# Every engine's steps put in another order in a two-layer transformer kernel

## What was changed

The five lists in `ORDERS` get a new order, found by a search on durations taken from a trace. The steps are the same ones, and so are buffers and the rules by which each step waits; the counts follow the lists. The numbers of steps between two uses of a unit change with them. The diff, cut to layer 0 and to the first lines of layer 1:

```diff
@@ -108,71 +108,67 @@
 
 ORDERS = {
     "sp": """
-        IDX:0 LUT XL:0 XL:1 LOAD:qk0 IDX:1 MASKS LOAD:qkv1 LOAD:v0 IDX:2 LOAD:wo0 IDX:3 STK:0:0 STK:0:1 STK:0:2 STK:0:3
-        NM:0:0 NM:0:1 STK:1:0 STK:1:1 STK:1:2 STK:1:3 LOAD:dn1_1 LOAD:dn1_0 NM:1:0 NM:1:1 LOAD:dn1_3
-        LOAD:gu1_0 LOAD:gu1_2 LOAD:gu1_5 LOAD:gu1_1 LOAD:wo1 LOAD:dn1_2 ROPE LOAD:gu1_6 LOAD:gu1_3 LOAD:gu1_4
-        LOAD:dn1_5 LOAD:dn1_4 STK:2:0 KEEP:2 STK:2:1 SPREAD:2:0 STK:2:2 STK:2:3 NM:2:0 SPREAD:2:1 NM:2:1 STK:3:0
-        SPREAD:2:2 LOAD:dn1_6 STK:3:1 STK:3:2 NM:3:0 STK:3:3 KEEP:3 SPREAD:3:0 NM:3:1 SPREAD:3:1 SPREAD:3:2 OUT:2
-        OUT:3
+        IDX:0 LUT XL:0 XL:1 MASKS LOAD:qk0 LOAD:qkv1 IDX:1 IDX:2 IDX:3 LOAD:v0 ROPE STK:0:0 STK:0:1 STK:0:2 STK:0:3
+        NM:0:0 NM:0:1 STK:1:0 STK:1:1 STK:1:2 STK:1:3 NM:1:0 NM:1:1 LOAD:dn1_1 LOAD:dn1_3 LOAD:wo0 LOAD:dn1_0 LOAD:gu1_0
+        LOAD:gu1_4 LOAD:gu1_1 LOAD:gu1_3 LOAD:gu1_2 LOAD:dn1_5 LOAD:dn1_6 LOAD:gu1_5 LOAD:dn1_2 LOAD:dn1_4 LOAD:gu1_6
+        STK:2:0 KEEP:2 STK:2:1 SPREAD:2:0 STK:2:2 STK:2:3 NM:2:0 SPREAD:2:1 NM:2:1 LOAD:wo1 SPREAD:2:2 STK:3:0 STK:3:1
+        STK:3:2 STK:3:3 NM:3:0 KEEP:3 SPREAD:3:0 SPREAD:3:1 SPREAD:3:2 NM:3:1 OUT:2 OUT:3
     """,
     "pe": """
-        WARM:5 X:0 WARM:0 WARM:11 WARM:3 QK:0 X:1 V:0 WARM:4 MAX:0:0 MAX:0:1 MXM:0:0 MXM:0:1 WARM:10 MAX:0:2 MXM:0:2
-        WARM:2 MAX:0:3 MXM:0:3 G:0:0 WARM:13 MAX:0:4 MAX:0:5 MXM:0:4 WARM:7 MXM:0:5 WARM:6 MAX:0:6 MXM:0:6 MAX:0:7
-        MXM:0:7 NM:0:0 NM:0:1 QK:1 ST:0:0 STM:0:0 G:0:1 ST:0:1 STM:0:1 ST:0:2 STM:0:2 ST:0:3 STM:0:3 PV:0:0 ST:0:4
-        STM:0:4 ST:0:5 STM:0:5 PV:0:1 ST:0:6 ST:0:7 STM:0:6 STM:0:7 PV:0:2 MAX:1:0 MXM:1:0 MAX:1:1 MXM:1:1 G:0:2
-        MAX:1:2 MAX:1:3 MXM:1:2 MXM:1:3 G:0:3 G:1:0 NM:1:0 PV:0:3 MAX:1:4 MAX:1:5 MXM:1:4 MXM:1:5 D:0:0 D:0:1 G:1:1
-        V:1 D:0:2 MAX:1:6 MAX:1:7 MXM:1:6 MXM:1:7 G:1:2 ST:1:0 STM:1:0 NM:1:1 D:0:3 ST:1:1 ST:1:2 STM:1:1 STM:1:2
-        G:1:3 TR:0 ST:1:3 PV:1:0 STM:1:3 OT:0 D:1:0 PV:1:1 ST:1:4 ST:1:5 STM:1:4 STM:1:5 G:0:4 D:1:1 G:0:5 PV:1:2
-        ST:1:6 ST:1:7 STM:1:6 STM:1:7 D:1:2 D:1:3 PROJ:0 D:0:4 D:0:5 PV:1:3 TR:1 G:1:4 OT:1 G:1:5 X:2 PROJ:1 QK:2
-        G:2:0 G:2:1 D:1:4 D:1:5 WARM:8 G:2:2 VR:2 G:2:3 G:2:4 CT:2 D:2:0 G:2:5 MAX:2:0 MXM:2:0 MAX:2:1 D:2:1 X:3
...
+        WARM:4 WARM:2 X:0 WARM:11 WARM:3 WARM:10 QK:0 X:1 WARM:6 WARM:7 V:0 WARM:0 MAX:0:0 MXM:0:0 MAX:0:1 MXM:0:1
+        MAX:0:2 MXM:0:2 WARM:5 WARM:13 MAX:0:3 MXM:0:3 MAX:0:4 MAX:0:5 MXM:0:4 MXM:0:5 G:0:0 NM:0:0 MAX:0:6 MXM:0:6
+        MAX:0:7 MXM:0:7 QK:1 G:0:1 NM:0:1 ST:0:0 STM:0:0 ST:0:1 STM:0:1 ST:0:2 STM:0:2 ST:0:3 STM:0:3 PV:0:0 ST:0:4
+        ST:0:5 STM:0:4 STM:0:5 PV:0:1 ST:0:6 STM:0:6 ST:0:7 STM:0:7 PV:0:2 MAX:1:0 MAX:1:1 MXM:1:0 MXM:1:1 PV:0:3
+        MAX:1:2 MXM:1:2 D:0:0 MAX:1:3 MXM:1:3 G:0:2 MAX:1:4 MAX:1:5 MXM:1:4 MXM:1:5 G:0:3 NM:1:0 D:0:1 MAX:1:6 MAX:1:7
+        MXM:1:6 MXM:1:7 G:1:0 V:1 NM:1:1 G:1:1 ST:1:0 ST:1:1 STM:1:0 D:0:2 STM:1:1 D:0:3 ST:1:2 ST:1:3 STM:1:2 STM:1:3
+        G:1:2 TR:0 ST:1:4 PV:1:0 STM:1:4 G:1:3 ST:1:5 ST:1:6 PV:1:1 STM:1:5 STM:1:6 D:1:0 D:1:1 ST:1:7 PV:1:2 OT:0
+        STM:1:7 G:0:4 D:1:2 G:0:5 D:1:3 PROJ:0 D:0:4 D:0:5 PV:1:3 TR:1 G:1:4 OT:1 G:1:5 X:2 PROJ:1 QK:2 D:1:4 G:2:0
+        G:2:1 D:1:5 G:2:2 WARM:8 VR:2 G:2:3 G:2:4 CT:2 D:2:0 D:2:1 D:2:2 MAX:2:0 MXM:2:0 G:2:5 X:3 MAX:2:1 MXM:2:1
...
     """,
     "act": """
-        VALUE:0:0 VALUE:0:1 VALUE:0:2 VALUE:0:3 HI:qk0 VALUE:0:4 X:0 VALUE:0:5 VALUE:0:6 VALUE:0:7 HI:v0 QK:0
-        VALUE:1:0 VALUE:1:1 VALUE:1:2 VALUE:1:3 VALUE:1:4 X:1 VALUE:1:5 V:0 WHI:0 VALUE:1:6 VALUE:1:7 VALUE:2:0
-        VALUE:2:1 VALUE:2:2 VALUE:2:3 WHI:1 HI:wo0 VALUE:2:4 NM:0:0 NM:0:1 VALUE:2:5 G:0:0 VALUE:2:6 QK:1 ST:0:0
-        VALUE:2:7 G:0:1 ST:0:1 ST:0:2 ST:0:3 PV:0:0 ST:0:4 ST:0:5 WHI:2 PV:0:1 ST:0:6 ST:0:7 H:0:0 VALUE:3:0 H:0:1
-        PV:0:2 G:0:2 VALUE:3:1 VALUE:3:2 VALUE:3:3 H:0:2 G:0:3 NM:1:0 VALUE:3:4 G:1:0 PV:0:3 VALUE:3:5 VALUE:3:6
-        G:1:1 V:1 H:0:3 H:1:0 VALUE:3:7 HI:dn1_0 ST:1:0 NM:1:1 G:1:2 ST:1:1 ST:1:2 H:1:1 WHI:3 ST:1:3 PV:1:0 OT:0
-        HI:qkv1 G:1:3 HI:dn1_1 PV:1:1 ST:1:4 H:1:2 ST:1:5 H:1:3 G:0:4 G:0:5 PV:1:2 H:0:4 ST:1:6 H:0:5 HI:gu1_0
-        HI:gu1_2 ST:1:7 PV:1:3 G:1:4 OT:1 HI:gu1_5 X:2 G:1:5 H:1:4 H:1:5 HI:gu1_1 G:2:0 G:2:1 H:2:0 ROTHI:2 G:2:2
...
+        VALUE:0:0 VALUE:0:1 VALUE:0:2 VALUE:0:3 HI:qk0 VALUE:0:4 X:0 VALUE:0:5 VALUE:0:6 VALUE:0:7 QK:0 HI:v0 X:1
+        VALUE:1:0 VALUE:1:1 VALUE:1:2 VALUE:1:3 VALUE:1:4 VALUE:1:5 WHI:0 V:0 VALUE:1:6 VALUE:1:7 VALUE:2:0 VALUE:2:1
+        G:0:0 NM:0:0 VALUE:2:2 VALUE:2:3 VALUE:2:4 VALUE:2:5 QK:1 VALUE:2:6 NM:0:1 VALUE:2:7 ST:0:0 ST:0:1 ST:0:2 G:0:1
+        ST:0:3 PV:0:0 WHI:1 ST:0:4 ST:0:5 H:0:0 PV:0:1 ST:0:6 ST:0:7 WHI:2 PV:0:2 H:0:1 VALUE:3:0 VALUE:3:1 VALUE:3:2
+        VALUE:3:3 VALUE:3:4 G:0:2 NM:1:0 G:0:3 VALUE:3:5 H:0:2 VALUE:3:6 G:1:0 VALUE:3:7 H:0:3 V:1 NM:1:1 ST:1:0 ST:1:1
+        H:1:0 G:1:1 PV:0:3 ST:1:2 ST:1:3 HI:dn1_1 H:1:1 HI:qkv1 ST:1:4 G:1:2 PV:1:0 WHI:3 G:1:3 PV:1:1 ST:1:5 H:1:2
+        ST:1:6 HI:wo0 H:1:3 ST:1:7 OT:0 G:0:4 G:0:5 H:0:4 H:0:5 HI:gu1_0 PV:1:2 PV:1:3 OT:1 G:1:4 X:2 HI:gu1_1 HI:dn1_0
+        H:1:4 HI:gu1_3 G:1:5 HI:gu1_2 H:1:5 HI:gu1_4 HI:gu1_5 G:2:0 G:2:1 ROTHI:2 H:2:0 G:2:2 HI:dn1_2 VR:2 HI:dn1_5
...
     """,
     "dve": """
-        BIT:0:0 DIFF BIT:0:1 BIT:0:2 LNS:0 BIT:0:3 LNS:1 LNN:0 SELECT:0:0 SELECT:0:1 LO:qk0 X:0 BIT:1:0 SELECT:0:2
-        SELECT:0:3 SELECT:0:4 SELECT:0:5 QK:0 SELECT:0:6 LO:v0 BIT:1:1 LNN:1 SELECT:1:0 SELECT:1:1 X:1 BIT:1:2
-        BIT:1:3 SELECT:1:2 BIT:2:0 SELECT:1:3 MAX:0:0 MAX:0:1 MAX:0:2 SELECT:1:4 SELECT:1:5 MAX:0:3 SELECT:1:6
-        MAX:0:4 MAX:0:5 MAX:0:6 MAX:0:7 BIT:2:1 SELECT:2:0 BIT:2:2 BIT:2:3 SELECT:2:1 SELECT:2:2 QK:1 SELECT:2:3
-        SELECT:2:4 BIT:3:0 SELECT:2:5 SELECT:2:6 BIT:3:1 LO:wo0 G:0:0 G:0:1 MAX:1:0 MAX:1:1 G:0:2 MAX:1:2 MAX:1:3
-        SELECT:3:0 SELECT:3:1 G:0:3 BIT:3:2 BIT:3:3 MAX:1:4 MAX:1:5 SELECT:3:2 G:1:0 SELECT:3:3 MAX:1:6 MAX:1:7
-        SELECT:3:4 G:1:1 SELECT:3:5 SELECT:3:6 TR:0 YP:0 G:1:2 OT:0 G:1:3 LO:qkv1 G:0:4 G:0:5 YP:1 YA:0 YF:0 LNS:2
...
+        BIT:0:0 DIFF BIT:0:1 BIT:0:2 BIT:0:3 LNS:0 LNS:1 SELECT:0:0 LNN:0 SELECT:0:1 LO:qk0 X:0 LNN:1 SELECT:0:2
+        SELECT:0:3 SELECT:0:4 QK:0 BIT:1:0 SELECT:0:5 LO:v0 SELECT:0:6 X:1 BIT:1:1 BIT:1:2 SELECT:1:0 SELECT:1:1 MAX:0:0
+        SELECT:1:2 SELECT:1:3 BIT:1:3 MAX:0:1 MAX:0:2 BIT:2:0 MAX:0:3 SELECT:1:4 MAX:0:4 MAX:0:5 SELECT:1:5 MAX:0:6
+        SELECT:1:6 BIT:2:1 BIT:2:2 SELECT:2:0 MAX:0:7 QK:1 SELECT:2:1 SELECT:2:2 SELECT:2:3 BIT:2:3 SELECT:2:4 G:0:0
+        SELECT:2:5 SELECT:2:6 BIT:3:0 BIT:3:1 BIT:3:2 G:0:1 MAX:1:0 BIT:3:3 MAX:1:1 MAX:1:2 MAX:1:3 SELECT:3:0 MAX:1:4
+        MAX:1:5 G:0:2 G:0:3 MAX:1:6 MAX:1:7 SELECT:3:1 G:1:0 SELECT:3:2 SELECT:3:3 SELECT:3:4 G:1:1 SELECT:3:5 TR:0
+        SELECT:3:6 YP:0 G:1:2 G:1:3 LO:qkv1 OT:0 G:0:4 LO:wo0 G:0:5 YP:1 YA:0 YF:0 LNS:2 TR:1 LNN:2 OT:1 G:1:4 X:2 G:1:5
...
     """,
     "pool": """
-        LNS:0 LNS:1 WLO:0 WLO:1 WLO:2 H:0:0 H:0:1 H:0:2 H:0:3 H:1:0 H:1:1 WLO:3 LO:dn1_0 H:1:2 H:1:3 H:0:4 H:0:5
-        LO:gu1_0 LO:gu1_2 LNS:2 LO:gu1_5 H:1:4 H:1:5 LO:gu1_1 ROT:2 H:2:0 LNS:3 H:2:1 LO:dn1_3 H:2:2 LO:gu1_3
...
+        LNS:0 LNS:1 WLO:0 WLO:1 H:0:0 WLO:2 H:0:1 H:0:2 H:0:3 H:1:0 H:1:1 WLO:3 H:1:2 H:1:3 LO:dn1_1 H:0:4 H:0:5
+        LO:gu1_0 LNS:2 LO:gu1_1 H:1:4 H:1:5 LO:gu1_2 ROT:2 LO:dn1_0 H:2:0 LO:gu1_4 H:2:1 H:2:2 LNS:3 LO:gu1_5 LO:gu1_3
...
     """,
 }
```

## What the kernel has to compute

```python
xn = layernorm(x)                      # layer 0
x = x + causal_attention(xn, W_qkv, W_proj) + ghost_ffn(xn)
xn = layernorm(x)                      # layer 1
x = x + rope_attention(xn, Wq, Wk, Wv, Wo) + experts(xn)

def ghost_ffn(x):                      # 688 inner columns, weights looked up in a table of 16 values
    h = silu(x @ lut[gate_idx].T) * (x @ lut[up_idx].T)
    return h @ lut[down_idx].T

def experts(x):                        # 8 experts of 176 columns, the two best of each token; one shared of 352
    comb = top 2 of softmax(x @ gate_w.T), as weights per token and expert
    y = sum over e of comb[:, e] * ((silu(x @ w1[e].T) * (x @ w2[e].T)) @ w3[e].T)
    return y + (silu(x @ sw1.T) * (x @ sw2.T)) @ sw3.T
```

## Baseline

| | us |
|---|---|
| median of 3 runs | 217.16 (216.42 to 228.0) |
| the profiled execution's own time | 216.43 |
| its span, slowest core (core 5) | 214.7 |
| spans of the other cores | 211.8 to 213.9 |
| mean granted TensorE clock, core 5 / the others | 0.959 / 0.974 to 0.983 |
| TensorE busy | 185.2 |
| VectorE busy | 156.9 |
| ScalarE busy | 128.7 |
| GpSimd busy | 95.8 |

### Its profile

How to read it: one execution, slowest core, us unless ns; L and a number is a source line. 1 busy time by engine, 2 the same in 40 slices (tenths; PEclk the granted TensorE clock), 3 DMA queues, 4 the chain that set the end, 5 groups by cost and what they waited for, 6 DMA issues and landing times.

```text
span 214.7 us, 4496 instructions; the slowest of 8 cores (211.8 to 214.7 us)
## 1 busy us (share of the span) xinstructions
PE 185.2 (86%) x1670; PEld 160.8 (75%) x1670; DVE 156.9 (73%) x285; ACT 128.7 (60%) x222; POOL 95.8 (45%) x98
## 2 busy tenths in 40 slices
PE   2282598789999979998999898799998999999993
PEld 1272576585598957897998787798887998889893
DVE  2889999999489998746599866886285765544662
ACT  4699878696799657982626723275562544562420
POOL 6520050400421316867766784684873073625320
PEclk9998579997699999999999999999999999999999
DMA  6890456004651301299600575301660403300011
GB/s 129 172 355 22 83 97 104 15 6 68 105 98 27 102 2 50 62 320 297 258 0 10 90 180 108 112 0 30 150 108 16 76 12 108 109 0 3 0 49 49
DMA packets 10744, 19.22 MB, mean 89 GB/s; under 512 B 2372, under 2 KB 4068, under 8 KB 10724
## 3 DMA queue, kind: packets, MB, share of 16 engines
q1 hardware_dynamic: 10724, 18.94, 36.1%
HBM read 12.04 MB, written 0.54 MB: 59 GB/s over the span
## 4 chain that ended last, share of the span: by engine, by line
PE 47%; DVE 20%; issue 6%; SPq 5%; DMA 3%; ACT 1%; DVEq 0%
DVE mx L960 6%; PE gu L566 5%; DVE values L861 5%; PE gu L568 5%; PE gu L567 5%; SPq L485 4%; PE pv L667 4%; PE acc L566 3%; PE acc L567 3%; PE acc L568 3%; DMA stk<-split 3%; PE paira L641 2%; PE pairb L641 2%; DVE th L1002 2%; PE pv L670 2%
## 5 line engine op out<-in xcount | busy, mean ns | idle before, releaser
L861 DVE COPY_PREDICATED values<-bits,values 128x1024 f32<-128x1024 uint16 (+1 forms) x28 | 39.0, 1421 | 0.7
L566 PE MATMUL gu<-xT,wG 128*128 128x256 f32 x112 | 32.9, 294 | 0.4 <-DVE hb L1009 0.4
L568 PE MATMUL gu<-xT,wG 128*128 128x256 f32 x112 | 31.6, 282 | 0.0
L567 PE MATMUL gu<-xT,wG 128*128 128x256 f32 x112 | 31.6, 282 | 0.0
L1045 POOL TENSOR_TENSOR hs<-hb,hs 128x256 fp32r<-128x256 f32 (+1 forms) x18 | 16.5, 918 | 31.3 <-ACT hs L837 31.3
L828 ACT ACTIVATE th<-gu 128x256 f32<-128x256 f32 (+1 forms) x40 | 15.3, 383 | 20.4 <-PE gu L568 20.3
L1073 POOL TENSOR_TENSOR hb<-hb,combB 128x256 f32<-128x256 f32 x22 | 16.5, 755 | 22.9 <-DVE hb L1009 19.0
L837 ACT CAST hs<-hb 128x256 fp32r<-128x256 f32 (+1 forms) x40 | 16.0, 408 | 17.8 <-POOL hb L1073 12.3
L1002 DVE SCALAR_TENSOR_TENSOR th<-th,gu 128x256 f32<-128x256 f32 (+1 forms) x40 | 16.5, 413 | 10.8 <-ACT th L828 10.8
L566 PEld LDWEIGHTS gu<-xT,wG 128*128 128x128 f32 x112 | 21.1, 188 | 1.5 <-DVE hb L1009 1.0
L1032 POOL TENSOR_TENSOR wA<-values,wA 128x1024 fp32r<-128x1024 f32 (+1 forms) x3 | 7.4, 2455 | 32.3 <-ACT wA L770 31.4
(11 more groups left out here) (199 smaller groups left out, 546.8 us busy)
## 6 DMA issues: line engine op xcount, KB each, us to landing
stk<-split SPq DMA_DIRECT2D x96, 64.0 KB, 2.3
rawG<-w_lin SPq DMA_DIRECT2D x7, 512.0 KB, 9.2
rawA<-w_lin SPq DMA_DIRECT2D x8, 256.0 KB, 4.3
combB<-comb_kept SPq DMA_DIRECT2D x4, 512.0 KB, 4.1
rawQ<-w_lin SPq DMA_DIRECT2D x1, 776.0 KB, 10.5
idx<-idx SPq DMA_DIRECT2D x3, 256.0 KB, 8.8
xt<-x_in SPq DMA_DIRECT2D x2, 256.0 KB, 4.6
rawB<-w_lin SPq DMA_DIRECT2D x1, 512.0 KB, 8.3
```

What stands on the lines that cost most here:

```text
L566: pe.matmul(out, lhs(0), rhs(0), start=start, stop=False, **more)
L567: pe.matmul(out, lhs(0), rhs(1), start=False, stop=False, **more)
L568: return pe.matmul(out, lhs(1), rhs(0), start=False, stop=stop, **more)
L861: dve.copy_predicated(value_of(r, kept), bit_of(r, bit), value_of(r, other)).then_inc(select_done, 1)
```

## Timing with the edit

The kernel now needs 5.3% more time.

The changed kernel takes 227.97 us (median of 4 runs, 227.26 to 228.81) against 216.79 us before: a ratio of 1.0528, 95% interval 1.0472 to 1.0585. It is 5.3% slower, where 215.1 us was predicted.

What follows compares the result with a forecast made beforehand. VectorE was taken to set the pace for the first 60 us, TensorE after that. Terms of -2 (VectorE), -1 (clock) and +1 (new pauses) summed to -2 us, 217.16 to about 215.1 us, 80% between 211.8 and 218.8.

Steps and rivals of the forecast that it cites:

- VectorE's total before the first attention's output: Start of the kernel: VectorE's work there unchanged, less one select and the first output weights' split, counted as -2 us.
- opens the first scores some 3 us sooner: Layer 0 start: batch 1's normalising step and the first row maximum stand earlier on VectorE, first scores some 3 us sooner.
- The clock, -1 us: TensorE at 50 to 60 us: lowered clock costs 3.4 us; with earlier pauses spread otherwise, 1 us comes back.
- New pauses in the full part, +1 us: Where TensorE is full, after about 60 us: reordering makes new pauses, counted as 1 us.
- The way to a slower time that was named: First output weights load late, their rounding holds ScalarE; first projection and layer 1 some 4 us later, 221 us.

## Afterwards

### Why the prediction was wrong

The main cause of the slowdown, so far as the runs isolate it: the new order put GpSimd's weight splits (subtractions of the rounded part of a piece of weights, 2.4 us for 1024 columns) beside VectorE instructions that wait until the split has ended. VectorE was busy 171.1 us instead of 156.9 with the same 285 instructions. Changing GpSimd's list alone, so that three splits stood later and four waited for VectorE (one did both), took VectorE to 163.3 us and the kernel from 228.0 to 223.6 us, 4.4 of the 11.2 us that the change had cost. With the zero products of the first layer (`WARM`) in their old places as well it took 221.5 us, so 6.5 us are back by the two edits.

The rest, 4.7 us by these medians and 1.75% (3.8 us) by the ratio measured beside the kernel before, was not isolated. In the kernel with both edits the stretch up to layer 1 is still 2.4 us longer than before the change (102.6 against 100.2) and the second layer 2.2 us (114.7 against 112.5). Not all meetings are undone in it: by an estimate from the traces (the length of VectorE's instructions beside GpSimd's, less the median length of their kind elsewhere) VectorE loses 3.0 us before the change, 17.7 after it and 8.9 with both edits, 1.1, 5.9 and 3.4 of it in the first layer. One such place shows that it costs time: in the kernels with GpSimd's splits moved, one split happened to run beside two steps that take bits from the table's indices on 29 cores (the pair took 3.6 us, and layer 1 started 45.5 to 48.0 us behind the pair's start) and not on three (0.9 us, and 44.2 to 44.3). Whether the 5.9 us that VectorE still loses beyond the kernel before make up the whole rest, or the new order of TensorE's own steps has a part, was not tested.

Point by point:

- That VectorE's total before the first attention's output stays as it was, less about 2 us: this is the step that failed first. It counted instructions at the length they had in the old order. The last of VectorE's selects, which decode the table weights, ended at 85.7 to 89.1 us on the eight cores instead of 80.6 to 83.0. Two selects beside a split of decoded weights took 4.64 us where they take 2.50 when GpSimd waits. The term of -2 us came out at +5.2 us at the start of layer 1.
- That batch 1's normalisation, moved ahead, opens the first scores some 3 us sooner: the step itself did come early, its transpose started at 18.99 us instead of 23.96. But the next product waited 3.02 us for the rest of the value weights, and the score products stand behind it in TensorE's list. As a mean of the eight cores the first row maximum of the scores started 1.8 us sooner (28.2 against 30.0 us), and by the last select the new order was some 5 us behind. A step that is early only moves the pause if what follows it isn't early too.
- The clock, -1 us: wrong sign. It was argued that other pauses would give back clock, without saying which. After the change TensorE worked 1.98 and 3.08 us in two windows of 5 us, the clock fell to 0.5 (1.2 GHz) and stayed there from 30 to 45 us on the slowest core. As a mean of the eight cores the lower clock added 11.4 us to TensorE's busy time over the whole kernel, where it had added 2.9. Yet half clock doesn't explain the time alone. In the profiled execution a core with a mean clock of 0.962 ended at 226.0 us and one with 0.917 at 226.4. With only the zero products put back the kernel took 230.7 us, and the four cores whose clock had come back to 0.962 still ended at 223.3 to 224.1 us, where the cores before the change ended at 211.8 to 214.7. With one split of GpSimd held back, VectorE gained 2.1 us on its selects and then waited 2.00 us for a row maximum's scores, made at half clock. That the two losses hide each other in this way is argued from that one place, and from the zero products helping only where the splits are apart.
- New pauses in the full part, +1 us: a mis-sized term. The second layer grew by 7.0 us (27.3 + 92.2 against 22.2 + 90.3), 4.0 of it TensorE's idle time and 2.6 the lower clock that came with it. With the old first layer and the new second one the kernel took 222.5 us. TensorE's largest pause in it, on the slowest core, was a wait of 2.50 us for the router's weights, on VectorE's side of which a 128x2 instruction took 1.27 us. With GpSimd's list alone changed, that layer takes 114.7 us, 4.8 of the 7.0 back.
- The way to a slower time that was named, 221 us by the first layer's output weights loaded late and holding up the first projection, didn't occur. The first projection waited 0.3 us on the slowest core, for VectorE's split of the attention output and not for a weight. Its price was nearer than the forecast by luck, for another reason.
- The range, 211.8 to 218.8, rested on rows of lengths only. Nothing in it stood for lengths that depend on what the other engine does.

Undoing one meeting of the two engines didn't change the time: with one split held back until batch 1's normalisation in layer 1 was done (4.62 to 0.73 us) the kernel took 228.3 us, and with the first decoded chunk's split held back until two selects were done 228.3. Several undone together did. Part of what the larger edit gained may come from the moved splits' places and not from the blocking alone; no run separates these two.

### What to carry to other kernels

A duration read from a trace belongs to its neighbours on the other engine too. Before two lists are reordered against each other, mark which VectorE instructions stretch beside a GpSimd instruction (here those with both operands in SBUF, and scalar operations from SBUF to SBUF) and which don't (here the reductions and products that read PSUM), and keep the long GpSimd ones beside the latter. When undoing one suspect changes nothing, look at what the next engine waits for before dropping it: here the gain of 2.1 us on two selects reappeared as a wait of 2.00 us for scores. And read an experiment's own new waits: with one split placed too late TensorE waited 4.3 us, which hid a real effect until the split was put back.

### What the runs showed of the hardware

- A small instruction waits for the end of the split as a large one does: on 128x2 values 0.15 us in the kernel before the change, 1.27 us after it, ending 0.03 us behind the 2.39 us split beside it. A product on 128x256 values that reads PSUM, 1 us earlier beside the same split, took its usual 0.42 us.
- Beside two splits in a row, two normalising instructions took 2.24 and 2.46 us, and the second ended 0.15 us behind the second split. Alone the pair takes 0.73 us.
- GpSimd waits too: a split of 1024 columns that began during a select took 3.08 and 3.24 us instead of 2.4.
- The profile counts this waiting as busy time. Nothing in the idle columns or in the releasers names a split of GpSimd as what blocked these instructions; only the mean length of a group shows it, as with the normalising instructions, whose mean rose from 524 to 892 ns (after the change):

```profile
L915 DVE TENSOR_SCALAR xn<-xt,mv,rstd 128x256 f32<-128x256 f32 x8 | 6.8, 892 | 0.0
```
